# First node stage of a four-layer GNN kernel: the residual's bias added on VectorE, with another order of the loads, of ACT's root and of the statistics

**Profile.** How to read it: one execution, slowest core, us unless ns; L and a number is a source line. 1 busy time by engine, 2 the same in 40 slices (tenths; PEclk the granted TensorE clock), 3 DMA queues, 4 the chain that set the end, 5 groups by cost and what they waited for, 6 DMA issues and landing times. The chain is left out here.

```text
span 2897.5 us, 39763 instructions
## 1 busy us (share of the span) xinstructions
PE 2420.0 (84%) x13447; PEld 2068.3 (71%) x13447; DVE 1586.2 (55%) x3019; ACT 1095.3 (38%) x1874; POOL 945.4 (33%) x754
## 2 busy tenths in 40 slices
PE   6979999999999699999999969947577375999566
PEld 5969898989898588888888858835232164777455
DVE  4633232333323466666566523368599875777554
ACT  2234333333333333333333336633466363333232
POOL 1001010101010322222222134409799354666566
PEclk9989999999999799999999979978788687999788
DMA  6101010101020422222222244313466385776544
GB/s 213 36 8 55 18 54 18 54 18 54 19 50 17 152 105 105 104 102 101 100 102 92 80 139 110 108 24 127 159 229 214 135 268 181 264 263 239 159 152 130
DMA packets 118707, 330.52 MB, mean 114 GB/s; under 512 B 25980, under 2 KB 39292, under 8 KB 100570
## 3 DMA queue, kind: packets, MB, share of 16 engines
q1 hardware_dynamic: 69128, 228.79, 21.5%
q0 software_dynamic: 42976, 99.29, 11.9%
q10 hardware_dynamic: 6530, 1.53, 0.3%
HBM read 247.97 MB, written 128.49 MB: 130 GB/s over the span
## 5 line engine op out<-in xcount | busy, mean ns | idle before, releaser
L136 PE MATMUL b_y_ps<-W23h,b_Rh 128*128 128x320 f32 x800 | 249.7, 312 | 0.0
L537 POOL DMA_INDIRECT b_X<-in_x,b_idx x40 | 40.3, 1008 | 633.5 <-PE b_tp_ps L717 622.8
L138 PE MATMUL b_y_ps<-W23h,b_Rl 128*128 128x320 f32 x800 | 246.3, 308 | 0.0
L137 PE MATMUL b_y_ps<-W23l,b_Rh 128*128 128x320 f32 x800 | 246.2, 308 | 0.0
L136 PE MATMUL b_hid_ps<-b_hTh,W1h 128*128 128x512 f32 x500 | 202.2, 404 | 7.9 <-ACT b_Rh L586 7.9
L136 PE MATMUL c_u_ps<-c_W3h,c_hTh 128*128 128x320 f32 x640 | 207.2, 324 | 0.0
L906 POOL TENSOR_TENSOR c_XB<-c_XB,c_b 128x2048 f32<-128x2048 f32 x20 | 87.5, 4399 | 362.3 <-DMA c_XB<-in_x 362.3
L137 PE MATMUL c_u_ps<-c_W3l,c_hTh 128*128 128x320 f32 x640 | 203.2, 318 | 0.0
L138 PE MATMUL c_u_ps<-c_W3h,c_hTl 128*128 128x320 f32 x640 | 203.2, 317 | 0.0
L137 PE MATMUL b_hid_ps<-b_hTl,W1h 128*128 128x512 f32 x500 | 200.8, 402 | 0.0
L138 PE MATMUL b_hid_ps<-b_hTh,W1l 128*128 128x512 f32 x500 | 200.7, 401 | 0.0
(11 more groups left out here) (378 smaller groups left out, 7082.1 us busy)
## 6 DMA issues: line engine op xcount, KB each, us to landing
c_X<-in_x SPq DMA_DIRECT2D x21, 1024.0 KB, 6.6
x<-n_O SPq DMA_DIRECT2D x20, 1032.0 KB, 4.9
g_X<-x SPq DMA_DIRECT2D x20, 1032.0 KB, 6.9
x<-c_XB SPq DMA_DIRECT2D x20, 1028.0 KB, 4.7
n_X<-x SPq DMA_DIRECT2D x20, 1028.0 KB, 7.4
x<-g_O SPq DMA_DIRECT2D x20, 1024.0 KB, 3.9
c_XB<-in_x SPq DMA_DIRECT2D x19, 1024.0 KB, 9.9
out<-g_B SPq DMA_DIRECT2D x19, 1024.0 KB, 4.8
```

What stands on the lines that cost most here:

```text
L136: pe.matmul(out, ah, bh, start=first, stop=False)
L137: pe.matmul(out, ah, bl, start=False, stop=False)
L138: return pe.matmul(out, al, bh, start=False, stop=last)
L537: pool.indirect_dma_start(X[:, i // GROUP, i % GROUP, :], None, a["x"][:, :], bass.IndirectOffsetOnAxis(idx[:, i:i + 1], 0), bounds_check= ...
```

**Starting point.**

- median of 3 executions: 2902.83 us (2901.37 to 2905.28)
- the profiled execution, whole: 2899.49 us
- its span, first to last instruction: 2897.5 us
- PE busy: 2420.0 us, 84% of the span
- VectorE (DVE) busy: 1586.2 us, 55%
- ACT busy: 1095.3 us, 38%
- POOL busy: 945.4 us, 33%
- mean granted TensorE clock: 0.919 of full speed
- the edited stage: from about 947 to 1684 us of the span

**Task.**

```python
h = jnp.maximum(_layernorm(x, axis=-1), 0.0)
...
agg = sums / jnp.maximum(cnt, 1.0)[:, None]
z = jnp.concatenate([h, agg], axis=1)
x = x + jax.nn.relu(z @ W3 + b3) @ W4 + b4
```

**Change tried.** POOL's two adds of b4 to XB in a round are taken out; VectorE does them in a new function `base`, behind the second and the fourth `add_run` of group 0. On SP the residual of group b for the next round is loaded as soon as group b of this round is stored, and the loads of X stand between the two stores; the first residuals are loaded in the prologue. On ACT `root(r + 1)` comes ahead of `hidden(r, 1, ..)`, and `norm_rows` starts one chunk later; `root1(r, 0)` comes one step later. On VectorE the means for the next X (`mean`) are split from `scale` and come before the first `add_residual`; `scale` comes behind it; `stats1` comes ahead of the `hidden` or `turned_rows` of its step; `mean1(r, 0)` comes behind the first pair of `turned_rows`, `scale1(r, 0)` behind the second. The semaphore of the outgoing reciprocal is split from out_step.

```diff
@@ SP @@
+                def next_residual(r, b):
+
+                    sp.wait_ge(stored[b], r * 16 + 16)
+                    residual(r * 2 + (2 + b), b)
+
                 sp.wait_ge(init, 2)
-                with sp.Fori(0, NR - 2) as r:
-                    sp.wait_ge(tp_ready, r * TPR + 2 * KF)
+                residual(0, 0)
+                residual(1, 1)
+                sp.wait_ge(tp_ready, 2 * KF)
+                load_round(1)
+                with sp.Fori(0, NR - 3) as r:
+                    store(r, r * 2, 0)
+                    next_residual(r, 0)
+                    sp.wait_ge(tp_ready, r * TPR + (TPR + 2 * KF))
                     for b in range(2):
-                        load(r * 2 + (2 + b), b)
-                    for b in range(2):
-                        sp.wait_ge(stored[b], r * 16)
-                        residual(r * 2 + b, b)
-                    for b in range(2):
-                        store(r, r * 2 + b, b)
...
+                        load(r * 2 + (4 + b), b)
+                    store(r, r * 2 + 1, 1)
+                    next_residual(r, 1)
+                for r in range(NR - 3, NR):
+                    store(r, r * 2, 0)
+                    if r < NR - 1:
+                        next_residual(r, 0)
+                        sp.wait_ge(tp_ready, r * TPR + (TPR + 2 * KF))
+                        load_round(r + 2)
+                    store(r, r * 2 + 1, 1)
+                    if r < NR - 2:
+                        next_residual(r, 1)
+                    elif r == NR - 2:
+                        sp.wait_ge(stored[1], 16 * (NR - 1))
+                        load_last(XB, 1, res_loaded)
@@ POOL, round_ @@
-                    for b in range(2):
-                        pool.wait_ge(res_loaded[b], r * 16 + (16 + late * b))
-                        pool.tensor_tensor(XB[:, b, :, 0:F], XB[:, b, :, 0:F], over(b4[:, :].unsqueeze(1), [P, GROUP, F]),
-                                           ALU.add).then_inc(res_ready, 1)
@@ ACT @@
                     for j in range(GROUP):
                         hidden(r, 0, Z_SLOT[j])
+                    root(r + 1)
                     for j in range(GROUP):
                         hidden(r, 1, Z_SLOT[j])
-                        if j == 0:
-                            root(r + 1)
-                        norm_rows(2 * j)
+                        if j:
+                            norm_rows(r + 1, 2 * j - 2)
+                    norm_rows(r + 1, 2 * GROUP - 2)
                     for j in range(GROUP):
                         turned_rows(r + 1, (2 * j, 2 * j + 1))
-                        if j == 0:
+                        if j == 1:
                             root1(r, 0)
@@ VectorE @@
+                def base(r, b, late):
+                    dve.wait_ge(res_loaded[b], r * 16 + (16 + late * b))
+                    dve.tensor_tensor(XB[:, b, :, 0:F], XB[:, b, :, 0:F], over(b4[:, :].unsqueeze(1), [P, GROUP, F]),
+                                      ALU.add).then_inc(res_ready, 1)
+
...
                     for j in range(GROUP):
                         add_run(r, 0, j)
+                        if j % 2:
+                            base(r, j // 2, late_base)
                     for j in range(GROUP):
                         add_run(r, 1, j)
                         hidden(r, 0, Z_SLOT[j])
                         stats(r + 1, late, 2 * j)
-                    for j in range(GROUP):
+                    mean(r + 1)
+                    for j in range(GROUP):
+                        add_residual(r, 0, j)
                         if j == 0:
                             scale(r + 1)
-                        add_residual(r, 0, j)
+                        else:
+                            stats1(r, 0, j - 1)
                         hidden(r, 1, Z_SLOT[j])
-                        if j:
-                            stats1(r, 0, j - 1)
                     for j in range(GROUP):
                         add_residual(r, 1, j)
                         if j == 0:
                             stats1(r, 0, GROUP - 1)
-                            mean1(r, 0)
+                        else:
+                            stats1(r, 1, j - 1)
                         turned_rows(r + 1, (2 * j, 2 * j + 1))
                         if j == 0:
+                            mean1(r, 0)
+                        elif j == 1:
                             scale1(r, 0)
-                        else:
-                            stats1(r, 1, j - 1)
                     stats1(r, 1, GROUP - 1)
                     mean1(r, 1)
                     scale1(r, 1)
```

More of the change, by code:

```diff
@@ L803, in layer0_nodes @@
     o_ready, o_out = sem("c_o"), sem("c_oout")
-    out_step, var1_ready, std1_ready, x1_ready = (sem("c1_" + n) for n in ("step", "var", "std", "x1"))
+    out_step, var1_ready, std1_ready, rstd1_ready, x1_ready = (sem("c1_" + n) for n in ("step", "var", "std", "rstd", "x1"))
     stored = [sem("c_st0"), sem("c_st1")]
@@ L867, in _, with load_round @@
-                for r in (NR - 2, NR - 1):
-                    sp.wait_ge(tp_ready, r * TPR + 2 * KF)
-                    for b in range(2):
[L870 to L873, removed]
-                        else:
[L875 to L883, removed]
+                def load_round(q):
+                    load(2 * q if q < NR else 0, 0)
+                    if q == NR - 1:
+                        load_last(X, 1, x_loaded)
+                    else:
+                        load(2 * q + 1 if q < NR else 1, 1)
@@ L893, in _, with round_ @@
                 pool.wait_ge(init, 2)
-                def round_(r, late):
+                def round_(r):
                     pool.tensor_copy(idx[:, :], keep["slot"][:, bass.ds(r * GT, GT)]).then_inc(idx_staged, 1)
@@ L904, in round_ @@
                     for b in range(2):
-                        pool.wait_ge(res_loaded[b], r * 16 + (16 + late * b))
-                        pool.tensor_tensor(XB[:, b, :, 0:F], XB[:, b, :, 0:F], over(b4[:, :].unsqueeze(1), [P, GROUP, F]),
-                                           ALU.add).then_inc(res_ready, 1)
-                    for b in range(2):
                         pool.wait_ge(run_loaded[b], r * 64 + 64)
                     pool.sem_inc(go, 1)
-                with pool.Fori(0, NR - 1) as r:
-                    round_(r, 0)
-                round_(NR - 1, 16)
+                with pool.Fori(0, NR) as r:
+                    round_(r)
             @block.scalar
@@ L920, in root @@
                     layer_norm_std(act, stt, keep["eps"]).then_inc(std_ready, 1)
-                    act.wait_ge(norm_ready, r + 1)
                 def root1(r, b):
@@ L926, in root1, with norm_rows @@
                     act.activation(one["std"][:, n], one["mv"][:, n, 1], ACT.Sqrt, bias=keep["eps"][:, 0:1]).then_inc(std1_ready, 1)
-                def norm_rows(first):
+                def norm_rows(r, first):
+                    act.wait_ge(norm_ready, r + 1)
                     for i in (first, first + 1):
@@ L947, in _ @@
                 for i in range(GROUP):
-                    norm_rows(2 * i)
+                    norm_rows(0, 2 * i)
                 split_on_act(act, W3raw, W3h[:, :, :], w3_loaded, 16, w_hi)
@@ L974, in stats, with mean @@
                         dve.bn_stats(stt["raw"][:, i, :], X[:, i // GROUP, i % GROUP, :]).then_inc(ln_step, 1)
-                def scale(r):
+                def mean(r):
                     dve.wait_ge(ln_step, r * 9 + GT)
@@ L980, in scale @@
                         dve.bn_aggr(stt["mv"][:, i, :], stt["raw"][:, i, :]).then_inc(var_ready, 1)
+                def scale(r):
                     dve.wait_ge(std_ready, r + 1)
@@ L1022, in mean1 @@
                 def mean1(r, b):
-                    dve.wait_ge(out_step, r * 10 + (5 * b + 4))
+                    dve.wait_ge(out_step, r * GT + (GROUP * b + GROUP))
                     dve.sem_inc(one["go"], 1)
@@ L1031, in scale1, with round_ @@
                     dve.wait_ge(std1_ready, r * 2 + (b + 1))
-                    dve.reciprocal(XB[:, b, :, F:F + 1], one["std"][:, n].unsqueeze(2)).then_inc(out_step, 1)
-                    dve.wait_ge(out_step, r * 10 + (5 * b + 5))
+                    dve.reciprocal(XB[:, b, :, F:F + 1], one["std"][:, n].unsqueeze(2)).then_inc(rstd1_ready, 1)
+                    dve.wait_ge(rstd1_ready, r * 2 + (b + 1))
                     dve.scalar_tensor_tensor(out=XB[:, b, :, F + 1:F + 2], in0=one["mv"][:, n, 0:1], scalar=-1.0,
                                              in1=XB[:, b, :, F:F + 1], op0=ALU.mult, op1=ALU.mult).then_inc(x1_ready, 1)
-                def round_(r, late):
+                def round_(r, late, late_base):
                     for j in range(GROUP):
                         add_run(r, 0, j)
+                        if j % 2:
+                            base(r, j // 2, late_base)
                     for j in range(GROUP):
@@ L1066, in _ @@
                     stats(0, 0, 2 * i)
```

(7 more changed lines are left out.)

**Predicted.** PE bounds the edited stage, with 42.0 us of waits for zl; 62.0 us off the profiled 2899.49 leaves 2837.5, and 3.3 us more to the median gives 2841 us, range 2836 to 2858.

**After the run.** Faster: a run takes 2.3% less time than it did.

The changed kernel takes 2834.47 us (median of four, 2833.69 to 2835.71), the kernel before beside it 2902.1: a ratio of 0.977, 95% interval 0.975 to 0.978, or 67.6 us less. I had forecast 2841 in a range of 2836 to 2858: the way and the mechanism were right, the figure was 6.5 us too high, and the low end of the range 1.5 us too high.

The account below looks back on a forecast made before the run.

Parts of the forecast that it names:

- (1): POOL's two adds per round go, and with them PE's 3.91 us idle, the clock behind it, late rounds' extra.
- (2): VectorE's two adds per round take 2.29 us each (bounds 0.69 and 4.4), hidden behind two additions into U.
- (5): SP's queue per round: XB1 issued at 11.4, landing at 16.1; latest harmless landing 17.9, so hidden with 1.8 us margin.
- (3): ACT's root ahead of the second hidden(), means ahead of the first residual addition: PE's 0.95 us loss per round goes.
- (4): VectorE's stats1 ahead of the zl or hTl pair costs nothing; 0.4 us off the tail.
- (6): Last group's 64-partition loads at 180 GB/s: XB1 lands near 17.4 in rounds 8 and 9; up to 3 us in range.
- The sum: Whole kernel: 60.6 us off nine rounds, 0.95 the first, 0.4 the tail: 62.0 off; 2837.5 profiled, 2841 median.
- clean round: A round of the edited stage without PE's waits: the first round without its small wait, 63.65 us.
- B: XB1's load on SP comes too late, its wait replacing the one removed: 2866 us at 2 us late; chance 0.16.
- C: XB1's lateness grown until the change loses: landing 5.1 us late plus 2.4 of clock, 2908 us; chance 0.04.
- D: Root's move wins nothing, as scale or stats1 delays zl equally: 0.95 us stays ten times, 2850 us; chance 0.11.
- E: POOL's add isn't what holds zl on VectorE; stretched zl stays: 2897 to 2903 us, no change; chance 0.03.

Follow-up runs that it names:

- e4: The kernel before, with each of POOL's two adds per round replaced by two fills that read nothing; 2845.64 us, ratio 0.981.
- e8: The changed kernel, each add of b4 followed by a same-size maximum of XB with itself on VectorE; 2857.04 us, ratio 0.984.
- e5: The changed kernel run once more, unedited; 2835.53 us, ratio 0.977.
- e1: The kernel before with only the root, the means and the scale moved, adds still on POOL, loads as before; 2892.5 us, ratio 0.9968.
- e9: e3 with one wait more: from the second round POOL's first add begins only when scale1 of the round before is done; 2846.61 us, ratio 0.981.
- e6: The changed kernel with the load of XB1 held back until PE has done tile 3 of u; 2853.12 us, ratio 0.984.
- e7: The changed kernel with the load of XB1 held back until PE has done tile 4 of u; 2901.37 us, ratio 1.0004.
- e3: The changed kernel with the adds of b4 back on POOL, all else as changed; 2853.44 us, ratio 0.983.

**Why the prediction was right, and where it missed.**

**POOL's adds and the lock (1).** Right, shown by e4 and by the changed kernel's zl of 0.69 us. Over the nine rounds behind the first e4 takes 579.72 us where before takes 633.49: 53.8 of the 62.0 us that the change wins there; the other 8.2 are the root's.

**The two adds on VectorE (2).** Right: 2.29 us forecast, 2283 to 2295 ns measured; hidden. The upper bound wasn't: (2) held that an add of 4.4 us would still be hidden at the second place, but it counted from 15.5, before the load has landed by (5) itself. In e8 that place costs 2.5 us a round, and only the first place hides 4.6 us.

**The root's place (3).** Right: 0.95 us a round forecast, 64.41 - 63.50 = 0.91 between e4 and the changed kernel.

**The statistics (4).** Right: the last scale1 of a round stands 3.6 us behind the start of the next where it stood at 4.05, 0.4 us earlier as forecast.

**SP (5) and the short group (6).** Right in the outcome, off in two figures: XB1 is issued at 12.1 and lands at 17.4 (11.4 and 16.1 forecast), and the latest harmless landing is 18.4 (17.9). The margin is 1.0 us, not 1.8. The rate of 401 GB/s was fair for a full stretch; but at the change from loads to the store the queue falls to 336, 205 and 304 GB/s in three windows of 1 us (1233 to 1236), and that I had left out. The 17.8 that the prediction got from a lower rate is nearer to the measured landing than its 16.1, but by luck: the windows of 1 us from 1228 to 1233 stand at 401 to 471. In rounds 8 and 9 nothing is late, so the 3 us for them in the range weren't needed (XB1 lands 15.9 us into round 8 and 17.3 into round 9).

**The sum** is the step that failed, and in it above all the step from the profiled run to the median. First, a clean round is 63.50 us and not 63.65: I took it from the first round, whose first matmul step, 977.34 to 977.71, is 0.37 us long where 0.23 is the rule (1041.94 to 1042.17), at a granted clock of 0.68 after 0.50 in the prologue. Nine times that is 1.4 us; the first round with the prologue gave 1.7 us where I had 1.35. So the stage shrank by 63.7 us (63.4 in e5) where I had 62.0. Second, I added 3.3 us to come from the profiled run to the median, taken from three runs. In the 35 runs of the kernel before beside e1 to e9 the median is 2900.5 (2900.0, 2900.5 and 2902.2 in the three groups): the profiled 2899.49 was an ordinary run, and the step should have been about 1 us. In the changed kernel it is 0.8 (2833.69 to 2834.47). Third, the range's low end allowed for a spread of 2 us between runs, taken from three; single runs of the kernel before lie 11.5 us apart in the fifteen beside e5 to e8 alone. The 6.4 us between 2840.8 and 2834.47 add up: 1.7 from the stage, 2.5 from the step to the median, 1.8 from the unedited stages, which I had taken to stay (3.8 us shorter ahead of the stage, 2.0 longer behind it), and 0.3 from the time of a run outside its span. The 1.8 is spread between runs: in e5 the unedited stages are only 0.1 us shorter in all. With a step of 1 us the range would have begun at 2833.7 and held the measured time, if barely.

**The rivals.** B and C rest on XB1 alone, and e6 puts the latest harmless landing 1.0 us behind the measured one; e7 shows what C would cost. D is out by e1, E by e4.

**What to carry to other kernels.**

When an elementwise operation of 0.7 us shows up at several microseconds, look at what the neighbouring engine runs in that time, and whether the first round, or any round in which the two don't meet, has the short figure; the difference between such rounds prices the change before anything is built. Moving work off the engine that blocks pays only if its input comes in time at the new place: the same move is 1.007 without the new order of the loads and 0.977 with it and the root's move, which is about 8 us of it. Take the clean round from the middle of such a stretch and not from its start, and take the spread from more than three runs when the claim is one in a thousand.

**What the runs showed of the hardware that was not expected.**

A VectorE operation of four elements per partition is held until POOL's add is done, as a large one is, if it has two SBUF inputs: 3.81 us for 0.17, ending 0.02 us behind the add (e3), while the additions into U, with one input in PSUM, keep their time beside it (and again in e9). And the same idle time of PE, 3.9 us, costs differently: the next 8 us stand at a granted clock of 0.79 in all seven such rounds of before and at 0.60 or 0.61 in three of e1's seven, and those three rounds are 1.1 us longer than e1's other four.
